# A layer loop of 14 rounds in a pass, in place of two

### Which function is being tuned?

```python
for i in range(DEPTH):                       # DEPTH = 4
    y = layernorm(h, ln1_w[i], ln1_b[i])
    qkv = (y @ qkv_w[i] + qkv_b[i]).reshape(B, NTOK, 3, HEADS, hd)   # 64, 197, 3, 8, 16
    q, k, v = ...
    attn = softmax(einsum('bhnd,bhmd->bhnm', q, k) * scale)
    o = einsum('bhnm,bhmd->bhnd', attn, v)
    h = h + (o @ proj_w[i] + proj_b[i])
    y = layernorm(h, ln2_w[i], ln2_b[i])
    y = gelu(y @ fc1_w[i] + fc1_b[i])
    h = h + (y @ fc2_w[i] + fc2_b[i])
```

### What was edited?

`middle` runs two passes of 14 rounds where it ran 14 passes of two: the seven pairs of a pass are written out, and a unit's pair is `it * LAP2 + j`. On ScalarE, the two `Square` operations of a round get an increment of the spare semaphore between their waits and themselves. What the rounds compute, and in which order, is as before.

```diff
         STEPS = 4
+        LAP2 = 7 if (PAIRS - 2) % 7 == 0 else 1
...
             def middle(base):
-                with eng.Fori(1, PAIRS - 1) as it:
-                    rnd((base + it, 0, it), prep=True, tail=True, old=True, sq=True)
-                    rnd((base + it, 1, it), prep=True, tail=True, old=True, sq=True)
+                with eng.Fori(0, (PAIRS - 2) // LAP2) as it:
+                    for j in range(1, LAP2 + 1):
+                        q = it * LAP2 + j
+                        rnd((base + q, 0, q), prep=True, tail=True, old=True, sq=True)
+                        rnd((base + q, 1, q), prep=True, tail=True, old=True, sq=True)
...
                         done(sc, "p_vared", shift(u, -1))
+                        passed(sc)
                         sc.activation(sqp, hu(u), ACT.Square).then_inc(sems["p_squared"], 1)
                     elif name == "t_sq":
                         done(sc, "t_added", u)
+                        passed(sc)
                         sc.activation(sq, hu(u), ACT.Square).then_inc(sems["t_squared"], 1)
```

### What did one profiled run look like?

How to read it: one execution, slowest core, us unless ns; L and a number is a source line. 1 busy time by engine, 2 the same in 40 slices (tenths; PEclk the granted TensorE clock), 3 DMA queues, 4 the chain that set the end, 5 groups by cost and what they waited for, 6 DMA issues and landing times. The chain is left out here.

```text
span 5840.5 us, 107411 instructions
## 1 busy us (share of the span) xinstructions
PE 4903.8 (84%) x29773; PEld 2783.7 (48%) x29773; DVE 4265.0 (73%) x9915; ACT 3707.7 (63%) x6767; POOL 2021.3 (35%) x1113
## 2 busy tenths in 40 slices
PE   7979888988988888998888889588777777877776
PEld 2235555555555555555555555233333333333332
DVE  2027777767777777777777777298888888888897
ACT  4536666656666656666666666476666666666664
POOL 0001111001111010111011100288888788878885
PEclk9989999999999999999999999689989989988998
DMA  9963333323333233333233333176666666666665
GB/s 108 111 69 55 50 48 45 48 48 49 50 50 50 42 48 49 49 50 50 43 50 47 48 47 49 35 253 236 244 239 241 238 244 239 243 242 236 240 248 203
DMA packets 355893, 691.29 MB, mean 118 GB/s; under 512 B 44407, under 2 KB 290080, under 8 KB 355712
## 3 DMA queue, kind: packets, MB, share of 16 engines
q1 hardware_dynamic: 355712, 689.37, 50.4%
HBM read 523.03 MB, written 11.26 MB: 91 GB/s over the span
## 5 line engine op out<-in xcount | busy, mean ns | idle before, releaser
L731 ACT ACTIVATE arena<-ps 128x394 f32<-128x394 f32 (+1 forms) x2048 | 904.8, 494 | 852.1 <-PE ps L646 850.6
L1494 DVE TENSOR_TENSOR_SCAN ps<-ps,arena 128x458 f32<-128x458 f32 x1024 | 1082.0, 1102 | 202.6 <-POOL arena L1162 129.0
L1162 POOL TENSOR_TENSOR arena<-arena 128x916 f32<-128x916 f32 x512 | 1102.3, 2167 | 362.4 <-DMA arena<-rows_bc 326.6
L836 DVE TENSOR_REDUCE arena<-ps 128x2 f32<-128x394 f32 (+1 forms) x2048 | 1056.6, 556 | 113.0 <-PE ps L625 113.0
L521 POOL TENSOR_SCALAR arena<-arena 128x788 bf16<-128x788 f32 x128 | 108.4, 847 | 2902.6 <-DVE arena L811 2902.6
L1416 ACT ACTIVATE ps<-arena 128x456 f32<-128x456 f32 x1024 | 649.1, 643 | 592.1 <-DVE ps L1494 584.6
L644 PE MATMUL ps<-arena 96*128 96x197 bf16 (+1 forms) x4096 | 808.0, 252 | 7.0 <-issue 5.9
L1291 PE MATMUL ps<-arena,ident 128*128 128x458 f32 x1024 | 547.6, 619 | 307.4 <-DVE arena L1502 303.3
L646 PE MATMUL ps<-arena 128*128 128x197 bf16 (+1 forms) x4096 | 804.4, 251 | 0.0
L625 PE MATMUL ps<-arena 96*128 96x197 bf16 (+1 forms) x4096 | 559.4, 255 | 146.4 <-DVE arena L836 122.7
L1502 DVE TENSOR_TENSOR arena<-ps,arena 128x458 f32<-128x458 f32 x1024 | 590.5, 618 | 0.0
(11 more groups left out here) (229 smaller groups left out, 7992.4 us busy)
## 6 DMA issues: line engine op xcount, KB each, us to landing
arena<-rows_bc SPq DMA_DIRECT2D x512, 916.0 KB, 4.5
arena<-arena SPq DMA_DIRECT2D x1536, 98.5 KB, 4.1
arena<-in_x SPq DMA_DIRECT2D x192, 196.0 KB, 19.0
out<-arena SPq DMA_DIRECT2D x32, 128.0 KB
rows_bc<-arena SPq DMA_DIRECT2D x64, 57.2 KB
out<-arena SPq DMA_DIRECT2D x32, 101.0 KB
arena<-in_txt SPq DMA_DIRECT2D x32, 32.0 KB, 4.0
arena<-in_L_tok_qkv_w SPq DMA_DIRECT2D x4, 192.0 KB
```

What stands on the lines that cost most here:

```text
L731: sc.activation(probs[0:KT[t], ap, t, 2 * j:2 * j + 2].rearrange("p b n -> p (b n)"), ps[0:KT[t], 2 + j, 0:2 * NT], ACT.Exp).then_inc(sems ...
L836: dve.tensor_reduce(negmax[0:KT[t], ap, t, 2 * j:2 * j + 2], ps[0:KT[t], j, 0:2 * NT].rearrange("p (b n) -> p b n", b=2), AX.X, ALU.max, n ...
L1162: pool.tensor_tensor(flat(inp[:, n % DEEP]), flat(du[:, par]), bcrep[:, n % RING, 0], ALU.mult).then_inc(sems["m_inp"], 1)
L1494: dve.tensor_tensor_scan(ps[:, 2 + k, 0:S2], ps[:, k, 0:S2], inp[:, n % DEEP, k], 0.0, ALU.mult, ALU.add).then_inc(sems["m_scan"], 1)
```

### How fast was the old version?

| | |
|---|---|
| time, median of 3 | 5839.01 us (5836.77 to 5849.36) |
| the profiled execution's own time | 5842.21 us |
| its span | 5840.5 us |
| granted TensorE clock, mean over the span | 0.939 |
| PE busy | 4903.8 us (84%), 29773 matmuls |
| DVE busy | 4265.0 us (73%) |
| ACT busy | 3707.7 us (63%) |
| POOL busy | 2021.3 us (35%) |
| all instructions | 107411 |

### What was predicted before the run?

It took TensorE to set the pace in the transformer layers, busy 22.16 us of a 24.57 us round. From 5839 us, minus 38 for late rounds, plus 29 for far jumps and 4 for increments: 5834 us, range 5806 to 5870.

### What happened to the run time?

The edit hardly moved the run time (+0.49%).

The changed kernel takes 5871.86 us (median of 8, 5858.16 to 5884.20), the kernel before beside it 5839.53 us (median of 8, 5830.66 to 5849.36): ratio 1.0049, 95% interval 1.0039 to 1.0058, so slower by about 29 us (the medians differ by 32 us). The profiled execution has a span of 5873.8 us against 5840.5 us, 33.3 us more.

What follows compares the result with a forecast made beforehand.

Steps and rivals of the forecast that it cites:

- The far jump: TensorE's jump back over a 14-round pass, once in each of four layers: 7.3 us over the clean round, 29 us added.
- If only first rounds of a pass are late, two of fourteen stay, and 38 us go.: Layer loops: VectorE's lateness, about 0.2 us, comes only at a pass's start, so longer passes save 38 us.
- the 44 us that it took for lateness: Four layer loops: time above 28 or 27 rounds of 24.57 us, a mean of 11 us a layer.
- The guess of 4 us for ScalarE's two increments: Increments ahead of ScalarE's Squares: guessed 0.03 us a round, 4 us added over 128 rounds, unpriced by any row.
- The named way to the other side: Layer loops: late VectorE belongs to every even round, so nothing goes, the jumps stay: 5872 us.

### Why was the prediction wrong?

The measured 5871.86 us lies just above the range of 5806 to 5870 us, and on the other side of the forecast's 5834 us.

- **The main cause of the loss.** A pass of two rounds stayed at hand once it was fetched; a pass of 14 does not, and the engines fetch it anew: 6.3 MB of instruction packets in place of 1.9 MB. The price has two parts. One is TensorE's jump back in each layer, behind which it stood idle, for 2.5 and 1.1 us in the second layer, with the clock granted at 0.89: the four rounds there took 120.6 us against 100.8 before, 19.7 us more. The other is short pauses inside the fresh code: the rounds in which VectorE's pauses cost took 19.0 us more than the same rounds before, those with ScalarE's 4.8 us. As all other rounds took 11.2 us less, the loops lost 32.3 us in the profiled executions. With TensorE alone on 14 rounds the kernel took 1.0031 times the time before, and only the four rounds behind the jumps were long, but for clock dips as the kernel before has them. With four rounds in a pass, and so 24 such jumps, it took 1.0250 times, 5.0 us more in each round behind a jump. With all rounds written out and no jump it took 0.9975 times, at nearly the same amount of fetched code.
- **The far jump, priced at 7.3 us in each layer, 29 us.** Right in its mechanism, a little too dear: 6.5, 5.7, 6.2 and 3.0 us over a round of 24.8 us, 21 us together. The jump from which it was read goes back over six written-out rounds and not 14 as the forecast had it; with four rounds in a pass TensorE stopped for as long (2.3 to 2.9 us), so nothing hung on it.
- **The step that failed: "If only first rounds of a pass are late, two of fourteen stay, and 38 us go."** Every second round took 24.80 us in place of 24.57, because VectorE came late there, and the forecast laid this on the start of a pass. But the lateness belongs to the first of the two rounds of each pair, not to the pass. In the first three layers every such round, where nothing else disturbed it, still took 24.79 us, and nothing went. In the fourth layer it fell to 24.64 us, and there alone the loop gained, 5.0 us: about 2 us by these rounds, the rest because it had one clock dip where the kernel before had four, less 3.0 us for the jump. That the lateness is VectorE's own stream is shown: with VectorE alone on 14 rounds the fourth layer's rounds took 24.67 us, and 24.81 us with the three others alone. That it is register work is argued from counts: instructions on VectorE that only set registers were 37 in the late round and 23 in the other before, 34 and 22 in the first three layers after, 26 and 22 in the fourth, against a lateness of 0.23, 0.21 and 0.07 us; with all rounds written out they were 25 and 21 (0.08 us), and in that kernel's fourth layer none in either (no lateness). No run changed them by themselves. The trace of before showed two kinds of round that alternate, and with two rounds in a pass "first of the pass" and "first of the pair" are the same rounds; the forecast took one for the other. It was also mis-sized: of the 44 us that it took for lateness, 53 late rounds of 0.23 us make only 12, and the rest were clock dips, which did not become fewer (14 rounds before, 20 after, the rounds behind jumps left out).
- **What the sum lacked: pauses in fresh code.** At fixed places VectorE stands still for some 0.2 to 0.4 us, and where TensorE waits for what follows, the wait grows and the clock often dips: a round of 24.57 us took 26.58 us. With VectorE alone on 14 rounds the kernel took 1.0039 times the time before. ScalarE pauses for 0.2 us in one round of each pass, with a like effect: 26.6 to 26.7 us for a round of 24.80. The rounds with pauses took 23.8 us more than the same rounds before.
- **The guess of 4 us for ScalarE's two increments.** Plain rounds took 24.57 and 24.79 us after as before, with the increments in them. They cost nothing that the traces show.
- **The named way to the other side, 5872 us,** had the right condition in three of four layers (the first round of every pair late, the jumps stay) and met the measured time, but partly by luck: the jumps were 21 us and not 29, the increments cost nothing, and the pauses, which it did not have, made up the rest.

What stays open: with TensorE, VectorE and the three other engines changed one at a time, the ratios (1.0031, 1.0039, 1.0011) add to 1.0081, more than the 1.0049 of all together. In part the stops overlap: the jump rounds alone lost 20, 8 and 7 us one at a time, and 21 us together. The rest probably lies in clock dips, whose number differs between kernels; what decides whether one follows a pause is not shown. Moving VectorE's code by 63 instructions took 14 us out of the rounds where its pauses had cost, put 9.5 us into another round of the pass, and gave a ratio of 1.0036 that could not be told from 1.0049.

### What carries over to other kernels?

A loop that is written out further is not only fewer jumps: look at the page's instruction queues first, since a body that fits is fetched once, and one that does not is fetched in every pass, with a stop of the engine at each jump back. Price it from a far jump that the kernel already has, count the jumps, look for new pauses of the other engines ahead of what the busiest one waits for, and either stay with the small body or write the loop out so far that no jump is left. When two kinds of round alternate with the pass, find out whether the pass or the parity makes them before counting on either.

### What did the runs show of the hardware?

- Four rounds in a pass, twice the size that stayed at hand, cost more than 14: 1.0250 against 1.0049. With 4.62 MB in place of 0.87 on the queue that carries TensorE's code, and a stop of TensorE of 2.3 to 2.9 us behind each of its 24 jumps, the body was not kept from one pass to the next. The Trainium skill, "Runtime: NRT & Kernel Launch", section "Instruction fetch mechanics", says that a taken branch to code outside the current window forces a fetch before the engine goes on; the trace agrees, with TensorE idle for 2.50 us at L647 behind the jump, and no such idle with two rounds in a pass.
- VectorE pauses at places 128 instructions, or twice that, apart, and not all of it is hidden: 0.38 us of idle at L861, 0.20 us at L815. The packets of the queue that carries VectorE's code hold 2.45 MB / 299 = 8.2 KB, those of TensorE's 3.88 MB / 237 = 16.4 KB. The same section gives 16 KiB for a block, and says that crossing one is mostly hidden; here the packets of TensorE agree with the size and those of VectorE do not. Mostly hidden holds by count, as four of the ten or so stretches of 128 instructions in VectorE's pass showed a pause, but the rounds in which three of these stood took 19.0 us more than before.
- A wait of TensorE that grew from 0.88 to 1.25 us was followed by a granted clock of 0.94 in that round, part of it below 2.4 GHz, the higher of its two levels (the other is 1.2 GHz); so a pause of 0.38 us made a round 2.0 us longer. Not each time: with VectorE alone on 14 rounds the same wait of 1.25 us was followed by a round of 24.96 us at 1.00.
